# Layernorm statistics at other places of VectorE's order, and four transposed rows in other PSUM banks, at the ends of two cross-attentions

**Trace summary.** One profiled execution on the slowest core, in us unless ns is written; L12 is line 12 of the kernel. 1 busy time (PEld: TensorE's weight loads), 2 busy tenths in 40 slices (PEclk: granted clock), 3 DMA queues, 4 the chain that ended last, 5 costly groups with the idle time before them and its releaser, 6 DMA issues. The chain is left out here.

```text
span 2293.3 us, 38175 instructions
## 1 busy us (share of the span) xinstructions
PE 2138.9 (93%) x12318; PEld 1863.9 (81%) x12318; DVE 1556.7 (68%) x3800; ACT 1248.8 (54%) x3339; POOL 558.2 (24%) x1274
## 2 busy tenths in 40 slices
PE   5999999999999899998999999999999998489993
PEld 4899999999998678887888888888888887368882
DVE  6777777777777785434666666666666667767776
ACT  4554545455544443324666666666666666257772
POOL 1000000001001022223333333323333332144541
PEclk7999999999999899999999999999999999789997
DMA  6112112112111120002111111111112111268886
GB/s 252 65 51 79 60 54 78 46 69 72 52 64 47 57 86 1 1 1 74 47 56 47 64 56 55 46 55 46 55 51 77 46 38 38 83 230 294 293 276 256
DMA packets 74387, 195.83 MB, mean 85 GB/s; under 512 B 8448, under 2 KB 39192, under 8 KB 61488
## 3 DMA queue, kind: packets, MB, share of 16 engines
q1 hardware_dynamic: 64432, 173.60, 21.6%
q0 software_dynamic: 7680, 16.80, 2.1%
q10 hardware_dynamic: 2176, 4.19, 0.5%
HBM read 177.78 MB, written 25.17 MB: 88 GB/s over the span
## 5 line engine op out<-in xcount | busy, mean ns | idle before, releaser
L594 PE MATMUL bank<-l_wkv_hi,l_ctxT 128*128 128x256 f32 (+1 forms) x1024 | 277.0, 342 | 7.8 <-DMA l_ctxT<-ctx_split 6.0
L997 DVE TENSOR_TENSOR l_v_lo<-bank,l_v_hi 128x128 fp32r<-128x128 f32 (+1 forms) x256 | 91.5, 358 | 216.0 <-ACT l_v_hi L825 214.6
L997 DVE TENSOR_TENSOR l_pT_lo<-bank,l_pT_hi 128x512 fp32r<-128x512 f32 x256 | 174.9, 683 | 81.7 <-ACT l_pT_hi L850 81.7
L844 ACT ACTIVATE l_probs<-l_scored,l_nbias 128x256 f32<-128x256 f32 x256 | 128.2, 502 | 168.8 <-DVE l_nbias L1050 165.7
L594 PE MATMUL bank<-l_wo_hi,l_oT_hi 128*128 128x512 f32 x512 | 209.1, 408 | 1.1 <-DVE l_oT_lo L997 1.1
L594 PE MATMUL bank<-xnT_hi,l_wq_hi 128*128 128x512 f32 x512 | 209.4, 409 | 0.0
L594 PEld LDWEIGHTS bank<-l_wkv_hi,l_ctxT 128*128 128x128 f32 x1024 | 181.8, 191 | 29.1 <-issue 7.0
L594 PE MATMUL bank<-xnT_lo,l_wq_hi 128*128 128x512 f32 x512 | 201.3, 393 | 0.0
L594 PE MATMUL bank<-xnT_hi,l_wq_lo 128*128 128x512 f32 x512 | 201.1, 393 | 0.0
L594 PE MATMUL bank<-l_wo_hi,l_oT_lo 128*128 128x512 f32 x512 | 200.8, 392 | 0.0
L594 PE MATMUL bank<-l_wo_lo,l_oT_hi 128*128 128x512 f32 x512 | 200.5, 392 | 0.0
(11 more groups left out here) (287 smaller groups left out, 5935.2 us busy)
## 6 DMA issues: line engine op xcount, KB each, us to landing
l_ctxT<-ctx_split SPq DMA_DIRECT2D x64, 1024.0 KB, 4.8
moe_raw_gu<-in_L_ffn_gate_up_proj SPq DMA_DIRECT2D x32, 1024.0 KB, 6.3
moe_raw_dn<-in_L_ffn_down_proj SPq DMA_DIRECT2D x32, 512.0 KB, 5.3
l_raw_a<-in_L_xattn_Wq SPq DMA_DIRECT2D x16, 512.0 KB, 5.8
l_raw_a<-in_L_xattn_Wo SPq DMA_DIRECT2D x16, 512.0 KB, 5.7
x_sb<-in_x SPq DMA_DIRECT2D x4, 1024.0 KB, 11.1
ctx_split<-ct SPq DMA_DIRECT2D x4, 1024.0 KB, 13.7
moe_raw_gu<-moe_y_rows SPq DMA_DIRECT2D x4, 1024.0 KB, 12.1
```

The costliest lines, as they stand in the source:

```text
L594: mm = nc.tensor.matmul(out, a[x], b[y], start=(i == 0), stop=(i == n - 1))
L844: ins = nc.scalar.activation(probs[u % 2][:, t, :], src, ACT.Exp, bias=nbias[:, i:i + 1], scale=scale, accum_out=rsum[:, i:i + 1])
L997: nc.vector.tensor_tensor(pair[1], src, pair[0].bitcast(F32), ALU.subtract).then_inc(done, 1)
```

**Starting point.**

| what | value |
|---|---|
| measured time, median of three | 2296.07 us (2296.07 to 2296.14) |
| profiled execution: its time, span | 2295.04 us, 2293.3 us |
| busy in the span: TensorE, VectorE, ScalarE | 2138.9 us (93%), 1556.7 us (68%), 1248.8 us (54%) |
| 741.00 to 771.60 us, end of the first attention: TensorE, VectorE busy; granted TensorE clock | 25.03, 20.16 of 30.60 us; 0.84 |
| in it, 742 to 750 us: granted clock of each stretch of 2 us | 0.50 |
| 1915.50 to 1957.00 us, end of the second attention: TensorE, VectorE busy; granted clock | 29.64, 32.38 of 41.50 us; 0.98 |

**Computes.**

```python
def _layernorm(x, axis=-1, eps=1e-05):
    m = jnp.mean(x, axis=axis, keepdims=True)
    v = jnp.var(x, axis=axis, keepdims=True)
    return (x - m) / jnp.sqrt(v + eps)
...
x = x + _L0_xattn_ref(_layernorm(x, axis=-1), ctx_1024, mask_BxS2_bf1, ...)   # 16 heads, 8 kv heads
x = x + _L0_ffn_ref(_layernorm(x, axis=-1), ...)                              # quantised gate, up, down
x = x + _L1_xattn_ref(_layernorm(x, axis=-1), ctx_1024, ...)                  # with rmsnorm of q and k
x = x + _L1_ffn_ref(_layernorm(x, axis=-1), ...)                              # 16 experts, the best 2
```

**Patch.** In the first attention (not rms) the statistics of a group's tiles 0 and 1 come after the next unit's first biases instead of before; those of tile 2, then of tile 3 with the moments, go into the next unit, behind split_o and between the last two split_kv. In the second (rms), in the units before the last, tile 0 keeps its place and tiles 1, 2, 3 and the moments come after split_k instead of before. The late tiles 4 and 5 are transposed into banks b_s, 6 and 7 into b_kv, with the waits that this needs.

```diff
-        ln_banks = [b_kv[0], b_kv[1], b_kv[0], b_kv[1], b_kv[0], b_kv[1], b_s[0], b_s[1]]
+        ln_banks = [b_kv[0], b_kv[1], b_kv[0], b_kv[1], b_s[0], b_s[1], b_kv[0], b_kv[1]]
...
                     elif q >= N1 + 6:
-                        pe.wait_ge(exp_done, count(UN, q - N1 - 3, NHG - 1, NG - 1))
+                        pe.wait_ge(ln_lo, q - 3)
+                    elif q >= N1 + 4:
+                        pe.wait_ge(exp_done, count(UN, q - N1 - 1, NHG - 1, NG - 1))
...
                         split_o(hg, g - 1, 1)
+                    if not rms and g > 0:
+                        statistics(hg, g - 1, (2, ))
...
                     split_kv(hg, g, 2)
+                    if not rms and g > 0:
+                        statistics(hg, g - 1, (3, ))
+                        moments(hg, g - 1)
                     split_kv(hg, g, 3)
...
                     if ending(hg, g):
                         low_late(2)
-                    else:
-                        statistics(hg, g, (0, 1))
+                    elif rms:
+                        statistics(hg, g, (0, ))
 
                     if not rms:
                         biases(hg, g + 1, 0)
+                        statistics(hg, g, (0, 1))
                     split_p(hg, g, 3)
                     if ending(hg, g):
                         low_late(3)
                         statistics(hg, g, (0, 1))
-                    else:
-                        statistics(hg, g, (2, 3))
-                        moments(hg, g)
                     if rms:
                         for h in range(nkv):
                             split_k(hg, g, h)
+                        if not ending(hg, g):
+                            statistics(hg, g, (1, 2, 3))
+                            moments(hg, g)
                     else:
                         denominators(hg, g + 1, 0)
```

**Outcome.** New time over old: 0.9962, so close to no change.

The kernel after takes 2287.36 us (2286.34 to 2288.64, six runs) against 2296.07 us (2295.45 to 2296.57, six runs): a ratio of 0.9962, 95% interval 0.9952 to 0.9972, 8.7 us or 0.38% faster. The profiled execution after took 2288.64 us with a span of 2286.9 us; with the 2293.3 us of before the two traces differ by 6.4 us, so they hold about three quarters of the measured gain. The execution profiled before (2295.04 us) was 1.0 us under its median and the one after (2288.64 us) 1.3 us over its own; that is the difference between 6.4 and 8.7.

What follows compares the result with a forecast made beforehand. TensorE was taken to be short of work, waiting for VectorE, which runs its list in order. First attention 5.0 plus second 1.9 made 6.9 us, shaded to 6.6: 2289.5 us, range 2286.0 to 2293.5.

Steps and rivals of the forecast that it cites:

- Waits at the hand-overs of the first attention: End of first attention: 1.54 us wait vanishes, first weighting about 2.5 us sooner; shorter hand-over one unit earlier, about 0.6 us.
- The clock: Last unit of first attention, at 0.50 from 742 to 750 us: if it then stays high, up to 2 us more.
- ScalarE waiting for later factors: End of first attention: ScalarE soon stands on factors of tiles 4 and 5, so 3.2 us are counted.
- The banks: Late transposes no longer wait for xnT's low parts: about 1.2 us kept in first attention, 0.9 in second.
- The statistics of the second attention: Second attention: split_k no longer follows three statistics and the moments; 2.0 us of kT_lo waits go, 1.0 kept.
- the cap that the prediction named: Second attention: biases come after the kT_lo waits and GpSimd's factors run on, so 1.0 of 2.0 us is kept.
- sign of a slower kernel: Moved moments make ScalarE wait on GpSimd's factors until a half-clock stretch appears in second attention: about 2299 us; slower 0.04.

**Why the prediction was right in direction, and where its terms were off.**

The prediction was 2289.5 us, 6.6 us faster; the kernel takes 2287.36, 8.7 us faster. The main cause of the gain is VectorE's order at the end of the first attention: statistics that nobody waits for yet no longer stand ahead of the biases and denominators of the softmax, for which TensorE waits. With that part of the change alone the kernel took 2290.48 us against 2295.45, and in its trace that attention shrank by 5.57 us. With the clock held at its upper level in both kernels, by unread transposes in TensorE's gaps, the moved statistics still made it 3.74 us shorter (59.98 to 56.24 us). Of the other 1.8 us, 1.05 came from a shorter stretch at 1.2 GHz, and some 0.7 are a wait for GpSimd's factors that shows only at the upper clock. The other banks, alone, gave 1.1 us in each attention, and the moved statistics of the second attention, alone, no gain in the time.

**Waits at the hand-overs of the first attention: right, and under-sized.** The prediction gave 0.6 us to the hand-over (the place where one unit's work passes to the next) a unit before the last. Counted from the same event, the trace after is 1.5 us ahead by 732 us, 0.8 of it at the first late wait, 0.62 us at 714.56 us in the trace before. That wait cost more than 0.62: the first matmul behind it also took 0.39 us where it otherwise took 0.28. At the last hand-over the first weighting (the product of the probabilities with V) came another 3.0 us sooner, against 2.5 predicted, so 4.5 in all; in each trace's own times it started at 741.13 us where it had started at 744.92, and the 1.54 us wait for the probabilities went as foreseen.

**The clock: the direction was right, the condition failed.** The prediction allowed 2 us more if the clock stayed high. It did not: it fell again, behind a gap of 2.75 us, but was low for about 3.5 us instead of 10, which gave 1.05 us. Together the last hand-over and the clock gave 4.0 us where 3.2 were counted. With the gaps of the kernel before filled, so that its clock never fell there, that attention was 2.66 us shorter. The Trainium skill, page "TensorE: Matmul & The Clock Gate", section "Terms", puts the penalty of a low clock at the time spent low times the share of pulses lost. For some 10 us at half clock that would be 5 us, as an estimate by that page; the run gave back 2.66. By the rows, only the 5.7 us from 744.92 to about 750.6 had TensorE at work without a wait, and half of that is 2.8 us; the measurement decides, and is within 0.2 us of the rule for the time in which the engine was not waiting anyway.

**ScalarE waiting for later factors: right, and it was hidden.** After the change ScalarE stands 2.40 us, until 748.10 us, for GpSimd's factors of tiles 4 and 5, but TensorE, slowed by the half clock, was no sooner. With the first attention's statistics moved and the clock held up by unread work it showed: TensorE waited 1.26 us.

**The banks: right.** 1.2 us were predicted for the first attention and 0.9 for the second. With the banks alone they gave 1.1 and 1.07, and the waits for the low parts of the transposed rows (1.70 and 1.1 us) turned into shorter ones for the low part of the probabilities (1.17 and 0.53 us).

**The statistics of the second attention: this step failed.** For the statistics put behind the splits of the keys the prediction kept 1.0 us. Both waits for the low parts of the keys did go, 2.0 us in all, but with this part alone the kernel took 2295.92 us against 2295.45, no change, and in its trace the second attention was 0.14 us shorter. TensorE ran ahead into a wait for the probabilities that grew from 0.84 to 1.77 us, and 6.8 us at half clock took most of the rest. With the clock held up by unread work, that attention was 0.83 us shorter, with a wait of 1.32 us for GpSimd in it: so the cap that the prediction named, GpSimd's factors, was there, and the clock, not in its sum for this attention, spent what was under it. The whole 1.1 us of the second attention is what the banks gave alone. The prediction's sign of a slower kernel, a half-clock stretch in the second attention too, did come, at 0.50 from 1920 to 1926 us. It came behind TensorE's wait of 1.77 us for the probabilities; ScalarE shows no wait for GpSimd from 1912 to 1930 us, and the kernel was faster all the same.

**The sum.** By the trace, the first attention gave 6.6 us (5.0 predicted) and the second 1.1 (1.9), so the two misses partly cancel in the sum. That makes 7.7 us, of which some 1.3 us are lost elsewhere, in code that is the same; the profiles differ by 6.4 us and the medians by 8.7, as the execution profiled before was 1.0 us under its median and the one after 1.3 us over its own. Alone, the three parts changed the median by 5.0, 2.2 and -0.5 us, 6.7 together; each is uncertain by about 2 us, so this does not contradict 8.7. What makes executions of one kernel differ by this much stays open. One candidate: the profile of before had no half-clock stretch at the end of the second attention, while two of the other profiles with that same order there had one and were 1.6 and 1.7 us longer; which of the timed runs of before had it was not measured.

**What to carry to other kernels.**

In an engine that works its list in order, look for work that has slack, such as statistics needed much later, standing ahead of work that another engine waits for: moving it behind, into idle time that the profile already shows, is worth the wait and what the wait triggers. Removing a wait pays only up to the next engine of the chain; before counting a wait as gain, find who would be the next to be late (here GpSimd's factors). Where TensorE stands in short gaps, price its clock apart, with unread work in the gaps, or its chance stretches get credited to the edit.

**What the runs showed of the hardware.**

The half-clock stretch is not fixed by the instructions alone. With only the banks changed, the first attention up to 748 us executes what the kernel before executes, with nearly the same waits (1.54 us in both, then 2.32 us against 1.98), yet, counted from the same event, the clock fell about 1 us later and rose about 2 us earlier: 62.64 against 60.45 us, half of it from the clock. At the end of the second attention, five profiles with the old order of the statistics had such a stretch twice, of some 3.4 us, and were then 1.6 and 1.7 us longer. In the first attention before, the clock fell behind gaps of 0.62 and 1.54 us; in the second, gaps of 0.84 and 1.98 us left it at 1.00 in that same profile.

Two multiplications of the probabilities by the reciprocals of their sums, 0.62 us elsewhere, took 1.84 us in the kernel after while GpSimd scaled the keys; VectorE's and GpSimd's timelines:

```profile
1907.78 1.84 DVE L1067 TENSOR_SCALAR l_probs<-l_probs,l_rden 128x256 f32<-128x256 f32 x2
```

```profile
1907.31 1.90 POOL L517 TENSOR_TENSOR l_kn<-l_kn,l_rr 128x1024 f32<-128x1024 f32 x1 [0.18 <-POOL l_rr L59]
```

A wait of TensorE for the probabilities of 0.83 us followed. This is not the change's doing: in the kernel before, the pair took 1.55 us beside the same work, and a wait of 0.52 us followed.

```profile
1913.42 0.67 DVE L1079 TENSOR_TENSOR x_sb<-bank,x_sb 128x512 f32<-128x512 f32 x1
...
1914.20 1.55 DVE L1065 TENSOR_SCALAR l_probs<-l_probs,l_rden 128x256 f32<-128x256 f32 x2
```

```profile
1913.44 1.90 POOL L517 TENSOR_TENSOR l_kn<-l_kn,l_rr 128x1024 f32<-128x1024 f32 x1 [0.18 <-POOL l_rr L59]
```

In all eight profiles the pair at this place ended 0.41 to 0.42 us behind the end of GpSimd's instruction, whenever it had begun, as if it had stood until GpSimd was done. VectorE's addition of a PSUM bank to x_sb at 1913.42 us, beside the same GpSimd instruction, took 0.67 us, as it does elsewhere. The Trainium skill, page "GPSIMD Engine Reference", section "Specifications", says that GpSimd's SBUF interfaces are shared with VectorE and contend with VectorE's instructions in a 2-port performance mode or with two inputs from SBUF. The trace agrees in that one kind of instruction is held and another is not; whether the multiplications run in such a mode no row shows, and no run moved one of the two instructions alone.
